# Fixed home tiles for the eight experts, four tiles for what is over, own weight buffers for tiles 2 and 3, and an early slot count for tokens 1 to 3

### What is the reference?

```python
h = tokenizer(x)                       # convolution, local attention per window, class token: 6 tokens per image
h = concat([cls_tok, h])
h = h + causal_attention_alibi(layernorm(h))        # layer 0, token t sees tokens 0 to t
h = h + ternary_ffn(layernorm(h))
h = h + gated_recurrence(layernorm(h))              # layer 1, runs from token 0 to token 5
h = h + moe(layernorm(h))

def moe(x):                            # x: (128, 6, 256), W1: (8, 256, 1024), W2: (8, 1024, 256), float32
    expert = mod(floor(x @ wr + br), 8)
    for e in range(8):
        y = relu(x @ W1[e] + b1[e]) @ W2[e] + b2[e]
        out = where(expert == e, y, out)
    return out
```

### Which lines change?

Tiles 0 to 7 now hold the first 128 rows of expert 0 to 7; rows beyond 128 of an expert go to tiles 8 to 11. Tiles 0 to 7 therefore have known experts. Tiles 2 and 3 get buffers of their own, made of memory that the patches no longer need, and are loaded from fixed addresses. The rows of tiles 0, 1 and 2 are gathered on TensorE (before: 0 and 1). The expert, rank and slot of tokens 1 to 3 are computed within token 4 and 5's part (`Q1` to `Q4`), and their share of the three gathers is done ahead; only tokens 4 and 5 are left for the end. The four lists of `ORDER` are new throughout, and some semaphores of the first loads are merged.

```diff
-NPAIR = (NT - 3) // 2
-NLAST = range(2 + 2 * NPAIR, NT)
+NSET = 4
+NPAIR = (NT - 1 - NSET) // 2
+NLAST = range(NSET + 2 * NPAIR, NT)
+NA = 3
+NB = NS - NA
+NOVER = NT - E
+NGATHER = 3
+FAR = float(1 << 20)
-FILL = {"consts": 9, "strip": 14, "rank": 5, "take": 3}
+FILL = {"consts": 9, "strip": 14, "rank": 3, "take": 5}
...
 # ORDER["dve"], end of the list
-... A2.4 S1.5 A3.4 S2a.5 S2b.5 A1.5 S4a.4 A2.5 S4b.4 A3.5 S5.4 S11b.3 S6.4 S4a.5 S8.4 S4b.5 ...
+... A2.4 S1.5 A3.4 S2a.5 S2b.5 A1.5 S4a.4 A2.5 S4b.4 A3.5 S5.4 Q1.0 S6.4 Q3.0 S4a.5 S8.4 S4b.5 ...
 # ORDER["pe"]: Q2.0 stands behind S3.5; ORDER["pool"]: ... S6.4 Q4.0 S4a.5 Q4.1 S4b.5 Q4.2 G3a.4 ...
...
+            def load_set(n):
+                done = s[f"set{n}_in"]
+                for k in range(KC):
+                    sp.dma_start(w1p[n][k], ap["L1_ffn_W1"][n, k * P:(k + 1) * P, :]).then_inc(done, 16)
+                sp.dma_start(b1s[n], vecT[:, n * FC + NVEC:(n + 1) * FC + NVEC]).then_inc(done, 16)
+                for c, width, place in w2_spans[n]:
+                    sp.dma_start(place, ap["L1_ffn_W2"][n, c * P:(c + width) * P, :].rearrange("(c p) n -> p c n", p=P)).then_inc(done, 16)
+                sp.dma_start(b2s[n], ap["L1_ffn_b2"][n:n + 1].partition_broadcast(P).rearrange("p e n -> p (e n)")).then_inc(done, 16)
...
             load_b2(0, 0)
+            sp.wait_ge(s["kv_done"], NPATCH)
+            sp.wait_ge(s["q_done"], NW)
+            sp.wait_ge(s["red_ready"], NW)
+            load_set(2)
+            load_set(3)
             sp.wait_ge(s["y0_ready"], 1)
             sp.dma_start(out.rearrange("b s c -> s b c")[0], ysb[0]).then_inc(s["cls_out"], 16)
-            sp.wait_ge(s["tiles_ready"], 1)
-            e1 = expert_of(slice(1, 2))
+            sp.wait_ge(s["o0T_T"], S)
             for load in (load_w1, load_b1, load_w2, load_b2):
-                load(e1, 1)
+                load(1, 1)
+            sp.wait_ge(s["hid_done"], 4)
+            load_w1(4, 0)
+            sp.wait_ge(s["y_done"], 1)
+            load_b1(4, 0)
+            load_w2(4, 0)
+            sp.wait_ge(s["hid_done"], 8)
+            load_w1(5, 1)
             sp.wait_ge(s["scattered"], 16 * NS)
+            load_x(3, 1)
+            load_x(4, 0)
             for b in range(2):
                 sp.dma_start(rest[b], sorted_rows[b * P:(b + 1) * P, C:]).then_inc(s[f"rest_in{b}"], 16)
...
+            def gather(n, ts):
+                for k in range(KC):
+                    for t in ts:
+                        ins = pe.matmul(spot[n][:, k * P:(k + 1) * P], pay[:, T0 + t, k * P:(k + 1) * P], take[:, n, t, :],
+                                        start=(t == 0 and k == 0), stop=(t == NS - 1 and k == KC - 1))
...
+            for n in range(NGATHER):
+                gather(n, range(NA))
...
+            pe.wait_ge(s["take_ready"], NGATHER + NB)
+            gather(0, range(NA, NS)).then_inc(s["xsT_T"], 1)
+            pe.matmul(pM0[:, 0:E], ones, seen[:, 0:E], start=True, stop=False)
+            for t in range(NA, NS):
+                ins = pe.matmul(pM0[:, 0:E], ones, hot[:, t * E:(t + 1) * E], start=False, stop=(t == NS - 1))
+            ins.then_inc(s["rank_done"], 1)
             pe.wait_ge(s["y0_ready"], 1)
             hidden(0, 0, 16, True)
-            gather(1)
+            pe.wait_ge(s["take_ready"], NGATHER + 2 * NB)
+            gather(1, range(NA, NS)).then_inc(s["xsT_T"], 1)
             output(0, 0, 16, True)
             hidden(1, 1, 16, False)
-            turn_rows(0, 16)
+            pe.wait_ge(s["take_ready"], NGATHER + 3 * NB)
+            gather(2, range(NA, NS)).then_inc(s["xsT_T"], 1)
             output(1, 1, 16, True)
+            for n in (2, 3):
+                hidden(n, n, SET_IN[n], False)
+                turn_rows(1 - n % 2, 16)
+                output(n, n, SET_IN[n], False)
...
+            def near_slot(t0, t1, bank):
+                r, c, c2 = slice(t0 * E, t1 * E), slice(t0, t1), slice(T0 + t0, T0 + t1)
+                link(v.tensor_tensor(rank[:, r], bank[:, r], hot[:, r], ALU.mult))
+                link(v.tensor_reduce(place[:, c], rank[:, r].rearrange("p (t e) -> p t e", e=E), AX, ALU.add))
+                v.tensor_scalar(far[:, c], place[:, c], float(P), FAR, ALU.is_ge, ALU.mult)
+                link(v.scalar_tensor_tensor(home[:, c], keyf[:, c2], float(P), place[:, c], ALU.mult, ALU.add))
+                return v.tensor_tensor(slot0[:, c], home[:, c], far[:, c], ALU.add)
...
+            key_one_hot(NA, NS).then_inc(s["hot_ready"], 1)
+            v.tensor_copy(tile_expert[:, 0:E], late[:, L_HOME:])
+            v.wait_ge(s["hot_ready"], 2)
+            v.wait_ge(s["rank_done"], 2)
+            link(near_slot(NA, NS, pM0))
...
+            takes(0)
+            takes(1)
+            v.wait_ge(s["rank_done"], 3)
 # then the tiles over are counted (cnt, til, cum, first) and sloti is formed, 15 small operations on VectorE
+            takes(2)
...
             tile(0, 0, 16)
-            rows(1, 1)
+            rows(1, 1, pM1[:, 0:C])
             tile(1, 1, 16)
-            rows(0, 2)
+            rows(0, 2, pKV[:, 0:C])
             v.wait_ge(s["cls_out"], 16)
-            finish(0, 0, 16)
+            finish(0, 0, 16, 16)
+            for n in (2, 3):
+                tile(n, n, SET_IN[n])
+                rows(1 - n % 2, n + 1)
+                finish(n - 1, n - 1, 16 if n == 2 else SET_IN[2], 16 * ((n - 1) // 2 + 1))
```

More of the change, by code:

```diff
@@ L97 @@
[L97 to L100, removed]
@@ L312, in build @@
         keyg = prod[:, 5, 0:S]
-        hot, rank, tge, tef = (prod[:, t, 0:n] for t, n in enumerate((NS * E, NS * E, NT * E, NT)))
+        scr = kv[:, 15, :]
+        hot, rank, over = (scr[:, k * NS * E:(k + 1) * NS * E] for k in range(3))
+        seen, tge = scr[:, 3 * NS * E:3 * NS * E + NB * E], scr[:, 3 * NS * E + NB * E:3 * NS * E + (NB + NOVER) * E]
+        place, home, far, slot0, tef = (scr[:, 256 + 8 * k:256 + 8 * k + n] for k, n in enumerate((NS, NS, NS, NS, NOVER)))
         expert0 = sb("expert0", [P, 1], I32)
@@ L327, in build @@
         w2b = [arena[:, (2 * b + 1) * WSZ:(2 * b + 2) * WSZ].rearrange("p (c n) -> p c n", c=FC) for b in range(2)]
+        w1p = [[w1b[b][:, k, :] for k in range(KC)] for b in range(2)]
+        w2p = [[w2b[b][:, c, :] for c in range(FC)] for b in range(2)]
+        w1p.append([arena[:, (4 * WSZ + k * F):(4 * WSZ + (k + 1) * F)] for k in range(KC)])
+        w2p.append([xTm[:, c // 2, c % 2 * C:(c % 2 + 1) * C] for c in range(4)]
+                   + [xp[:, c // 2, c % 2 * C:(c % 2 + 1) * C] for c in range(4)])
+        w1p.append([la_wkv[:, :, :].rearrange("p k n -> p (k n)"), pe_sb[:, 0:4, :].rearrange("p r n -> p (r n)")])
+        w2p.append([cwT[:, c, :] for c in range(NCH)] + [pe_sb[:, 4, :], pe_sb[:, 5, :], la_wq[:, 0, :]])
+        w2_spans = {2: [(0, 4, xTm[:, :, :].rearrange("p a (c n) -> p (a c) n", n=C)),
+                        (4, 2, xp[:, 0, 0:2 * C].rearrange("p (c n) -> p c n", n=C)),
+                        (6, 2, xp[:, 1, 0:2 * C].rearrange("p (c n) -> p c n", n=C))],
+                    3: [(0, NCH, cwT[:, :, :]), (NCH, 2, pe_sb[:, 4:6, :]), (NCH + 2, 1, la_wq[:, 0:1, :])]}
+        SET_IN = {n: 16 * (KC + 2 + len(w2_spans[n])) for n in (2, 3)}
         xrow = [kv[:, 0, b * C:(b + 1) * C] for b in range(2)]
@@ L330, in build @@
         ysb = [kv[:, 3, b * C:(b + 1) * C] for b in range(2)]
-        b1s = [kv[:, 4, b * FC:(b + 1) * FC] for b in range(2)]
-        b2s = [kv[:, 13 + b, 0:C] for b in range(2)]
+        b1s = [kv[:, 4, b * FC:(b + 1) * FC] for b in range(NSET)]
+        b2s = [kv[:, 13 + b % 2, b // 2 * C:(b // 2 + 1) * C] for b in range(NSET)]
         xsT = [kv[:, 5, b * C:(b + 1) * C] for b in range(2)]
@@ L336, in build @@
         iota = late[:, L_IOTA:L_IOTA + P]
[L337 removed]
+        take = kv[:, 9:13, :].rearrange("p a b -> p (a b)")[:, 0:NGATHER * NS * P].rearrange("p (n t j) -> p n t j", n=NGATHER, t=NS)
         blank = kv[:, 14:16, :].rearrange("p a b -> p (a b)")[:, 0:PAY]
[L341 removed]
+        names = """consts_in vecs_in token_in wts_in wkv_in bcs_in blank_out
             v_step a_step p_step
@@ L478, in _ @@
             load_b2(0, 0)
+            sp.wait_ge(s["kv_done"], NPATCH)
[3 more added lines that the diff above has]
+            load_set(3)
             sp.wait_ge(s["y0_ready"], 1)
             sp.dma_start(out.rearrange("b s c -> s b c")[0], ysb[0]).then_inc(s["cls_out"], 16)
-            sp.wait_ge(s["tiles_ready"], 1)
-            e1 = expert_of(slice(1, 2))
+            sp.wait_ge(s["o0T_T"], S)
             for load in (load_w1, load_b1, load_w2, load_b2):
-                load(e1, 1)
+                load(1, 1)
[6 more added lines that the diff above has]
+            load_w1(5, 1)
             sp.wait_ge(s["scattered"], 16 * NS)
+            load_x(3, 1)
+            load_x(4, 0)
             for b in range(2):
                 sp.dma_start(rest[b], sorted_rows[b * P:(b + 1) * P, C:]).then_inc(s[f"rest_in{b}"], 16)
```

(204 more changed lines are left out.)

141 lines of the change are left out of this document (72 added, 69 removed).

### What did one profiled run look like?

How to read it: one execution, slowest core, us unless ns; L and a number is a source line. 1 busy time by engine, 2 the same in 40 slices (tenths; PEclk the granted TensorE clock), 3 DMA queues, 4 the chain that set the end, 5 groups by cost and what they waited for, 6 DMA issues and landing times.

```text
span 452.8 us, 7255 instructions
## 1 busy us (share of the span) xinstructions
PE 433.0 (96%) x2343; PEld 333.3 (74%) x2343; DVE 279.9 (62%) x641; ACT 155.5 (34%) x412; POOL 184.5 (41%) x304
## 2 busy tenths in 40 slices
PE   8999999999999999999999979999989988999995
PEld 7767686668675766765767667896685877999994
DVE  0324852998778868498987888876976222333322
ACT  2426344645445744444645411004400111111211
POOL 2456374478445563574743050134751300111011
PEclk9999999999999999999999999999998999999999
DMA  8999994040000000004100500000000959999990
GB/s 316 372 274 226 157 236 181 2 159 0 3 1 1 0 0 3 0 1 151 65 2 10 178 23 1 1 1 1 0 1 25 284 172 341 360 375 348 362 323 15
DMA packets 36143, 56.28 MB, mean 124 GB/s; under 512 B 4559, under 2 KB 27311, under 8 KB 36112
## 3 DMA queue, kind: packets, MB, share of 16 engines
q1 hardware_dynamic: 33552, 52.42, 37.2%
q0 software_dynamic: 976, 1.97, 1.6%
q10 hardware_dynamic: 1584, 1.50, 1.1%
HBM read 50.57 MB, written 6.17 MB: 125 GB/s over the span
## 4 chain that ended last, share of the span: by engine, by line
PE 68%; DVE 17%; DMA 5%; POOL 4%; issue 4%; ACT 2%; SPq 0%; POOLq 0%; DVEq 0%; ACTq 0%
PE pConv L904 16%; PE pKV L826 15%; PE pM L826 8%; PE pM L1176 7%; PE pXm L890 3%; PE pHT L832 2%; DVE att L1225 2%; DMA sorted_rows<-pay,sloti 2%; DMA arena<-in_L_ffn_W 2%; PE pXm L1164 2%; PE pHT L1164 2%; PE pXl L1164 2%; PE pConv L1164 2%; DVE prod L1224 2%; PE pXm L863 2%
## 5 line engine op out<-in xcount | busy, mean ns | idle before, releaser
L904 PE MATMUL pConv<-cwT,xTm 128*128 128x256 f32 x288 | 74.5, 382 | 0.8 <-ACT vecT L556 0.7
L826 PE MATMUL pKV<-la_wkv,xhT 128*128 128x512 f32 x144 | 67.7, 592 | 0.0
L904 PEld LDWEIGHTS pConv<-cwT,xTm 128*128 128x128 f32 x288 | 50.7, 190 | 13.0 <-issue 7.8
L814 POOL DMA_INDIRECT out<-kv x12 | 11.7, 972 | 81.9 <-DVE kv L1585 81.9
L719 POOL TENSOR_TENSOR red_sum<-red_sum,pe_sb 128x256 f32<-128x256 f32 x32 | 27.6, 863 | 39.1 <-ACT pe_sb L534 38.9
L1176 PE MATMUL pM<-arena,kv 128*128 128x256 f32 x192 | 43.5, 380 | 0.0
L826 PEld LDWEIGHTS pKV<-la_wkv,xhT 128*128 128x128 f32 x144 | 25.7, 190 | 19.4 <-issue 18.7
L1176 PEld LDWEIGHTS pM<-arena,kv 128*128 128x128 f32 x192 | 35.5, 190 | 4.4
L1278 DVE BATCH_NORM_STATS2 bnp<-pe_sb 128x6 f32<-128x256 f32 x36 | 15.1, 418 | 36.9 <-ACT pe_sb L534 36.4
L944 PE MATMUL pXm<-w_qkv,cst 128*128 128x128 f32 x304 | 37.0, 275 | 0.0
L944 PEld LDWEIGHTS pXm<-w_qkv,cst 128*128 128x128 f32 x304 | 36.0, 192 | 1.2 <-issue 1.0
(11 more groups left out here) (266 smaller groups left out, 892.3 us busy)
## 6 DMA issues: line engine op xcount, KB each, us to landing
arena<-in_L_ffn_W SPq DMA_DIRECT2D x26, 1024.0 KB, 6.8
arena<-in_x SPq DMA_DIRECT2D x6, 1764.0 KB, 9.2
sorted_rows<-kv SPq DMA_DIRECT2D x1, 3078.0 KB, 25.4
kv<-in_L_ffn_b SPq DMA_DIRECT2D x13, 128.0 KB, 4.7
kv<-sorted_rows ACTq DMA_DIRECT2D x10, 128.5 KB, 5.3
kv<-sorted_rows SPq DMA_DIRECT2D x10, 128.0 KB, 5.7
w_qkv<-in_L_attn_W_qkv SPq DMA_DIRECT2D x1, 768.0 KB, 11.3
kv<-in_L_tok_conv_w SPq DMA_DIRECT2D x1, 588.0 KB, 4.6
```

What stands on the lines that cost most here:

```text
L826: ins = pe.matmul(dst, lhs(k), w[:, k, n0:n1], start=(k == 0), stop=(k == KC - 1))
L904: ins = pe.matmul(pConv[:, 0:C], l, cwT[0:k, c, :], start=(c == 0), stop=(c == NCH - 1))
```

### How fast was the old version?

| | before |
|---|---|
| time, median of 3 runs | 454.81 us (453.71 to 455.19) |
| profiled execution: its time / its span | 454.99 us / 452.8 us |
| TensorE matmul busy | 433.0 us (96%) |
| VectorE busy | 279.9 us (62%) |
| ScalarE / GpSimd busy | 155.5 us (34%) / 184.5 us (41%) |
| DMA, mean over the span | 56.28 MB, 124 GB/s |

### What happened to the run time?

The edit hardly moved the run time (+0.41%).

| | before | changed |
|---|---|---|
| time, median | 454.82 us (20 runs, 453.71 to 457.19) | 456.91 us (20 runs, 455.65 to 458.37) |
| ratio to before, 95% interval | | 1.0041 (1.0032 to 1.0051) |
| profiled execution: time / span | 454.99 / 452.8 us | 458.37 / 456.2 us |
| TensorE matmul busy | 433.0 us | 432.4 us |
| GpSimd busy | 184.5 us | 193.8 us |

The kernel became 0.41% slower, where 449.4 us had been forecast. The execution behind the profile is the longest of the 20, 1.5 us above the median, so its differences are a little larger than the median's. Its mean granted clock, 0.978, is also the lowest of the 20 (0.978 to 0.991).

The account below looks back on a forecast made before the run. Behind token 5 a chain of small steps, then TensorE, was taken to bound the kernel: 454.8 - 5.2 (tile 3 earlier) + 0.5 (early slot matmuls) - 0.7 (new order) = 449.4 us, range 444.3 to 453.6.

Parts of the forecast that it names:

- it lands near 368.3 if its 16.8 us from slots to landing hold: Scatter to the table: slots at about 351.5 us, 2.6 later than before, plus an unchanged 16.8 us to landing.
- the strongest way to the other side: 3 MB of weights for tiles 4 and 5 push scatter landing back 6 us: 455.5 us; slower by over 0.3%: 0.08.
- tile 3 could start at 371.6 us and was put at 376.8: Tile 3's start: 371.6 us after gathers and three tiles; the scatter delays it to 376.8, 5.2 earlier than 381.98.
- the early slot work fits VectorE's waits in tokens 4 and 5; I charge 0.5 us: Early slot work in tokens 4 and 5: hidden in VectorE's waits, with 0.5 us charged for its matmuls.
- the new order: New order of the first 343 us: 0.7 us of gain.
- The front: From the experts' one-hot, ending at 344.57 us before, to tile 0's start: gets shorter, tile 0 at about 347.8.
- its four terms: One-hot to tile 0: 0.5 us ranking, 1.4 slots and takes, 1.0 for 8 gather matmuls, 0.4 copy.
- its 15 more small operations: Ahead of the scatter's slots: some 15 more small operations, putting the slots at about 351.5 us, 2.6 later.
- Tiles 3 to 11 at TensorE's own pace: Tiles 3 to 11: bound by TensorE alone, 65.5 us, 7.28 each; that rate stays.
- Landing of the scatter to tile 2's product: Landing near 368.3 us, read-back of about 2.4 us transfer, two adds finishing tile 0; tile 2's product at about 373.3.

### Why was the prediction wrong?

**The main cause.** The change starts 3 MB of weights for tiles 4 and 5 while the five scatters are under way. The last scatter then took 13.48 us from issue to landing, against 10.45 in the kernel before, where 2 MB had been asked for as the first scatter began, and 6.45 with the same loads asked for only afterwards. With nothing else changed that one move took the kernel from about 457.1 to 447.35 us, 1.7% faster than before the change. In its trace 7.0 us of the gain are the scatter and 3.0 the clock of the step below. The tiles' new independence of their weights is real, but it moved the bottleneck to the scatter and then made the scatter slower.

**Step that failed: "it lands near 368.3 if its 16.8 us from slots to landing hold".** They did not. Slots to landing was 19.9 us, 3.1 more. The danger was named as the strongest way to the other side, and not put into the sum. It should have been: the 10.45 us of the kernel before already contained weights beside the scatter, and the change raised 2 MB to 3 and started two of the three around the last scatter's issue. Which of the two mattered more stays open. (The price of that way has a slip of 0.1 us: 449.4 and 6 make 455.4, not 455.5.)

**Second step: a clock that is not in the sum.** The prediction let TensorE idle before tile 3's rows and charged the product behind it at full speed. Its own numbers held such a stretch: tile 3 could start at 371.6 us and was put at 376.8. Here a wait of 3.5 us, in token 4, was enough for the clock to fall. The wait was 6.5 us, the granted clock fell from 2.4 to 1.2 GHz, and tile 2's output product took 6.70 us in place of 3.46: 3.2 us. Filler products in the wait shortened it to 5.34 us and the median by 2.9 (1.65 in the trace); with the scatter out of the way it took 3.69 us without any.

**Third step: "the early slot work fits VectorE's waits in tokens 4 and 5; I charge 0.5 us".** On VectorE and TensorE it does fit. The nine 0/1 matrices for it stood on GpSimd, though, and were not costed: 6.8 us there, in front of the decay (the product of the recurrence's state with its gate) that token 4 waits for. Token 4 began 1.6 us earlier on VectorE, thanks to the new order (right in sign, 0.7 had been given), but the one-hot of tokens 4 and 5 came 2.2 us later than before. Part of it is the clock again: TensorE idles 3.5 us in token 4, runs the next filler and product at half speed, and the fixed number of fillers behind them then ends 1.1 us after the result they were to bridge to is ready (338.96 to 340.05 us). Making the nine matrices on VectorE, 1.84 us in a wait, gave 3.3 us back.

**What held.** The front: from the one-hot to tile 0's first matmul 3.2 us had been estimated (its four terms add up to 3.3), 3.9 were measured, against 9.6 in the kernel before. The chain from the one-hot to the slots of the scatter, with its 15 more small operations: 6.9 us reckoned, 7.0 measured. Tiles 3 to 11 at TensorE's own pace: 65.0 us against 65.5, which counted from the landing of W1, 0.23 us ahead of the first matmul. Landing of the scatter to tile 2's product: 5.6 us against 5.0.

**The sum.** Forecast for tile 3's start was 376.8 us, measured 385.8. The 9.0 us between them are 2.2 us of late tokens, 3.1 us of scatter, 0.6 us from landing to the product, and 3.2 us of clock (9.1 by the rounded terms). The median missed its forecast by less, 7.5 us: the profiled execution lies 1.5 us above the median, and tiles 3 to 11 took 0.5 us less than forecast. With the 0/1 matrices on VectorE and the weights behind the scatter the kernel took 444.02 us, less than the 449.4 forecast. One reason is that the forecast's 16.8 us from slots to landing held the cost of 2 MB of weights beside the scatter, and that is gone too: the last scatter took 6.11 us.

### What carries over to other kernels?

When a change frees a buffer or an address early, look at what its DMA will run beside: a load that nobody waits for can stretch the one transfer that everybody waits for, so put it behind that transfer if its consumer has slack. Price "small" helper operations on the engine that they are put on, in front of what they stand. And a TensorE wait of several microseconds costs the wait and then the work behind it at half clock; first take the wait away, since fillers left in after that are plain cost (here 13 of them, 3.1 us of work, started tile 3 2.0 us later).

### What did the runs show of the hardware?

- Five indirect scatters of 128 rows of 2 KB: 6.1 to 6.5 us from the last issue to landing without other traffic, 10.45 us beside 2 MB of weights, 12.7 to 13.5 us beside 3 MB. The 1 MB loads were slow as well: 14.0 us in the median beside the scatter, 6.9 over the whole kernel; how much of this is the scatter and how much their running beside each other is open. From 360 to 367 us the 16 DMA engines were taken (share 1.12) and moved 152 GB/s.
- A 128x128 float32 comparison against an iota took 0.20 us on VectorE (1.84 us for nine) and 0.70 to 0.84 us on GpSimd.
- A GpSimd addition of 128x256 that took 0.72 us in the kernel before took 1.97 us when it stood beside a VectorE multiplication of two SBUF operands (311.85 us in the changed kernel; VectorE's ran from 311.74 to 313.23). The Trainium skill's page "SBUF — State Buffer", section "SBUF: two separate sides", calls this an exclusive lock that one of the two holds for the whole instruction; the row agrees nearly, since the addition, 0.72 us of work, ended 0.59 us behind VectorE's instruction. The 1.2 us more stood in GpSimd's queue ahead of the decay too.
- TensorE's clock fell to 1.2 GHz in and behind a wait of 1.91 us in the run with fillers, though 5.97 us of full work stood just before it; in the kernel before it stayed at 2.4 GHz over waits of 1.8 us (367.25 to 369.06 us) and 1.6 us (380.6 to 382.21 us). It also fell in the changed kernel's waits of 3.5 and 6.5 us. What made the difference is open.
